# A two-MoE, one-attention kernel: weight loads, empty-slot writes, tile tables and row gathers rearranged

### What is the reference?

```python
x = x + 0.5 * moe(layernorm(x))        # x: 16 x 256 x 128, float32
x = x + local_attention(layernorm(x))  # 16 heads of 8, window +-16, token 0 global
x = x + 0.5 * moe(layernorm(x))

def moe(x):                            # 8 experts, top 2, hidden 512
    logits = xt @ Wr + br
    gate = softmax(where(top-2 mask, logits, -inf))
    h = relu(einsum('td,edh->teh', xt, W1) + b1)
    y = einsum('teh,ehd->ted', h, W2) + b2
    return einsum('ted,te->td', y, gate)
```

### Which lines change?

W1 is loaded on 128 partitions (its last row is then overwritten by b1, in a transfer that waits for W1 and is issued behind the other weight loads), and W1's last row comes to all 128 partitions by a broadcast DMA; the products and copies that spread it go. `pad` writes 9 blocks in place of 15 and is called for one expert per tile, behind that tile's load. The second MoE's tiles get two phases: the table of tiles 0 to 22 is made in the last attention step, after 15 batches are routed, the table of the others behind tile 1. `gather` has four buffers in place of two (they now lie in `xn`) and runs one step further ahead.

```diff
-    PHASES = (tuple(... for g in range(UNITS[0] - 1)) + (TILES,), (TILES,))
+    PHASES = (tuple(... for g in range(UNITS[0] - 1)) + (TILES,), (W[1] * TOPK * (UNITS[1] - 1) // SH - E + 1, TILES))
-    PAD_AT, TABLE_AT, REACHED_AT = 10, {0: 2, 4: 3}, 32
+    PAD_AT, TABLE_AT, REACHED_AT = (2, 4), ({0: 2, 4: 3}, {1: 1}), 32
-        yg = sb("yg", [P, 2, TOPK, UT, D])
+        b2f = sb("b2f", [2, E, D])
+        YG = 4
+        OWN = 2 * W[1] * TOPK * DW
+        yg = xn[:, :, :, :].rearrange("p n k c -> p (n k c)")[:, OWN:OWN + YG * TOPK * UT * D].rearrange(
+            "p (u k t d) -> p u k t d", u=YG, k=TOPK, t=UT)
...
-        def pad(sp, ffn):
+        def pad(sp, ffn, e):
...
-            for e in range(E):
-                n = 1 if e < E - 1 else E
-                for k in range(n):
+            for k in range(1 if e < E - 1 else 2):
...
-            sp.dma_start(w1f[0:D - 1, :, :], W1[:, 0:D - 1, :].rearrange("e d h -> d e h")).then_inc(w1_loaded, 16)
-            sp.dma_start(w1f[D - 1:D, :, :], b1[None, :, :]).then_inc(w1_loaded, 16)
-            sp.dma_start(w1_last[0:1, :, :], W1[:, D - 1:D, :].rearrange("e o h -> o e h")).then_inc(last_loaded, 16)
+            sp.dma_start(w1f[:, :, :], W1.rearrange("e d h -> d e h")).then_inc(w1_loaded, 16)
+            sp.dma_start(w1_last[:, :, :], W1[:, D - 1:D, :].rearrange("e o h -> o e h").broadcast_to([P, E, H])
+                         ).then_inc(last_loaded, 16)
             sp.dma_start(w2f[:, :, :, :], W2.rearrange("e (j p) d -> p e j d", p=P)).then_inc(w2_loaded, 16)
             for k, w in enumerate((Wq, Wk, Wv, Wo)):
                 sp.dma_start(wnat[:, k, :], w).then_inc(weights_loaded, 16)
+            sp.wait_ge(w1_loaded, 16)
+            sp.dma_start(w1f[D - 1:D, :, :], b1[None, :, :]).then_inc(b1_loaded, 16)
...
+            def pad_between(ffn, t):
+                e = t - PAD_AT[ffn]
+                if 0 <= e < E:
+                    if e == 0:
+                        sp.wait_ge(ends_done, ffn + 1)
+                    pad(sp, ffn, e)
...
             def less_last_row():
-                pool.wait_ge(w1_loaded, 16 * 2)
+                pool.wait_ge(w1_loaded, 16)
+                pool.wait_ge(last_loaded, 16)
                 for e in range(E):
-                    pool.wait_ge(last_spread, e + 1)
...
-                if fetch:
-                    gather(i + 2, par(i, odd))
+                if 0 < i + 3 < B:
+                    gather(i + 3)
...
             for u in range(2):
                 pool.wait_ge(rows_stored[u], 16 * ((TILES + 1 - u) // 2))
+            gather(0)
             batches(pool, attention_step)
...
-            def spread_last(experts):
-                for e in experts:
-                    act.wait_ge(last_full, e + 1)
-                    nc.scalar.copy(w1_last[0:D - 1, e, :], banks[6 + e % 2][0:D - 1, :]).then_inc(last_spread, 1)
...
             def high_weights(experts):
                 for e in experts:
+                    if e == 0:
+                        act.wait_ge(b1_loaded, 16)
                     act.wait_ge(w1_less, e + 1)
...
                     norms(i, par(i, odd), project, route)
+                if i == B + 1:
+                    count_tiles(1, 0)
+                    tile_table(1, 0)
...
-                    if ffn == 0 and t in TABLE_AT:
-                        tile_table(0, TABLE_AT[t])
+                    if t in TABLE_AT[ffn]:
+                        tile_table(ffn, TABLE_AT[ffn][t])
...
             batches(dve, attention_step)
-            count_tiles(1, 0)
+            count_tiles(1, 1)
             end_of_rows(1)
-            tile_table(1, 0)
             expert_tiles(1)
...
                 pe.wait_ge(table_done, tables_by(ffn, 0))
+                pe.wait_ge(slot_done, BASE[ffn] + UNITS[ffn])
...
-                nc.tensor.matmul(banks[6 + e % 2], ones_row[:, :], w1_last[0:1, e, :], start=True, stop=True
-                                 ).then_inc(last_full, 1)
```

More of the change, by code:

```diff
@@ L43, in macaron_kernel @@
     BASE = (0, UNITS[0])
-    PHASES = (tuple(W[0] * TOPK * (g + 1) // SH - E + 1 for g in range(UNITS[0] - 1)) + (TILES,), (TILES,))
+    PHASES = (tuple(W[0] * TOPK * (g + 1) // SH - E + 1 for g in range(UNITS[0] - 1)) + (TILES,), (W[1] * TOPK * (UNITS[1] - 1) // SH - E + 1, TILES))
     N_PHASES = UNITS[0]
-    PAD_AT, TABLE_AT, REACHED_AT = 10, {0: 2, 4: 3}, 32
+    PAD_AT, TABLE_AT, REACHED_AT = (2, 4), ({0: 2, 4: 3}, {1: 1}), 32
     RING = NT // (W[0] * TOPK)
@@ L72, in macaron_kernel @@
         w1s_all = sb("w1s_all", [P, P], F16)
-        ones_row = sb("ones_row", [1, P])
         b2hl = sb("b2hl", [P, E, D], F16)
@@ L115, in macaron_kernel @@
         y_at_i = sb("y_at_i", [P, TOPK, NT], I32)
+        run_last = sb("run_last", [1, 1])
         run_add, run, run_i = sb("run_add", [1, TILES]), sb("run", [1, TILES]), sb("run_i", [1, TILES], I32)
@@ L179, in macaron_kernel @@
         probT = w1f_flat[:, HG * NQ * 2 * QB:2 * HG * NQ * 2 * QB].rearrange("p (n a q) -> p n a q", a=2, q=QB)
-        b2f = yg[0:2, :, :, :, :].rearrange("p u k t d -> p (u k t d)").rearrange("p (e d) -> p e d", d=D)
         picked = prob[:, 0:TOPK * NT * E // (2 * QB), :].rearrange("p n (t e) -> p (n t) e", e=E)
@@ L210, in macaron_kernel @@
         w1_loaded, w2_loaded = sem("w1_loaded"), sem("w2_loaded")
-        last_loaded, last_full, last_spread = sem("last_loaded"), sem("last_full"), sem("last_spread")
+        last_loaded = sem("last_loaded")
+        b1_loaded = sem("b1_loaded")
         w1_less, wh_done, wl_done = sem("w1_less"), sem("wh_done"), sem("wl_done")
@@ L229, in macaron_kernel @@
         y_full, y_done = sem("y_full"), sem("y_done")
-        fetched, add_chain, added = [sem(f"fetched{u}") for u in range(2)], sem("add_chain"), sem("added")
+        fetched, add_chain, added = [sem(f"fetched{u}") for u in range(YG)], sem("add_chain"), sem("added")
         tagged, centred = sem("tagged"), sem("centred")
@@ L259, in macaron_kernel @@
         N_WEIGHT_LOADS = 4
-        N_CONSTS = 14
+        N_CONSTS = 13
         taken_reset, ends_done = sem("taken_reset"), sem("ends_done")
@@ L337, in rows_in @@
             return (xs, DW) if ffn else (x1, D)
-        def pad(sp, ffn):
-            starts = nc.values_load_multi_w_load_instructions(
-                pad_row[0:1, :], engines=(mybir.EngineType.SP,), min_val=0, max_val=E * REGION - SLOT_T)[1]
+        def pad(sp, ffn, e):
+            start = nc.values_load_multi_w_load_instructions(
+                pad_row[0:1, e:e + 1], engines=(mybir.EngineType.SP,), min_val=0, max_val=E * REGION - SLOT_T)[1][0]
             to, width = rows_in(ffn)
-            for e in range(E):
-                n = 1 if e < E - 1 else E
-                for k in range(n):
-                    sp.dma_start(to[bass.ds(starts[e] + k * SLOT_T, SLOT_T), :].rearrange("(s p) d -> p s d", p=P),
-                                 no_token[:, e, :, 0:width]).then_inc(padded, 16)
+            for k in range(1 if e < E - 1 else 2):
+                sp.dma_start(to[bass.ds(start + k * SLOT_T, SLOT_T), :].rearrange("(s p) d -> p s d", p=P),
+                             no_token[:, e, :, 0:width]).then_inc(padded, 16)
         @block.sync
@@ L396, in phase_ready @@
                         else:
+                            n = UNITS[1] - len(PHASES[1]) + p + 1
                             for u in range(2):
-                                sp.wait_ge(scattered[u], scattered_by(UNITS[1] + u, u))
+                                sp.wait_ge(scattered[u], scattered_by(n + (n + u) % 2, u))
                         if top == TILES:
-                            sp.wait_ge(padded, 16 * (2 * E - 1) * (ffn + 1))
+                            sp.wait_ge(padded, 16 * (E + 1) * (ffn + 1))
+            def pad_between(ffn, t):
[4 more added lines that the diff above has]
+                    pad(sp, ffn, e)
             def next_load(ffn, t):
                 if t < TILES:
-                    if ffn == 1 and t == 0:
-                        sp.wait_ge(ends_done, 2)
-                        pad(sp, 1)
                     phase_ready(ffn, t)
@@ L414, in _ @@
             for t in range(TILES):
-                if t == PAD_AT:
-                    sp.wait_ge(ends_done, 1)
-                    pad(sp, 0)
                 next_load(0, t + AHEAD)
+                pad_between(0, t)
                 store_rows(t)
@@ L421, in _ @@
                 next_load(1, t)
+                pad_between(1, t)
             for u in range(2):
@@ L469, in _ @@
             nc.gpsimd.memset(expert_step[:, 1:E], 1.0).then_inc(const_done, 1)
-            nc.gpsimd.memset(ones_row[:, :], 1.0).then_inc(const_done, 1)
             n = [0]
@@ L625, in scatter, with gather @@
                         ).then_inc(scattered[u] if ffn else group_scattered[m], 16)
-            def gather(m, u):
-                wait_some(pool, added, m - 1)
+            def gather(m):
+                u = m % YG
```

(25 more changed lines are left out.)

### What does the profiler show before the change?

One profiled execution on the slowest core, in us unless ns is written; L12 is line 12 of the kernel. 1 busy time (PEld: TensorE's weight loads), 2 busy tenths in 40 slices (PEclk: granted clock), 3 DMA queues, 4 the chain that ended last, 5 costly groups with the idle time before them and its releaser, 6 DMA issues.

```text
span 923.0 us, 25861 instructions
## 1 busy us (share of the span) xinstructions
PE 585.1 (63%) x9812; PEld 486.6 (53%) x9828; DVE 597.1 (65%) x1901; ACT 314.6 (34%) x763; POOL 428.2 (46%) x643
## 2 busy tenths in 40 slices
PE   2000653485999547777776778777776209999930
PEld 2000252384999435565655656565665207999930
DVE  7200067883677436788888888878887526888744
ACT  1000232242455223444444444444442104555510
POOL 8000477878000122366666566565645313666640
PEclk9999999998999877888999988888887658999975
DMA  3001211244233100000000000000000062333337
GB/s 104 26 26 60 72 46 58 66 127 138 76 90 86 50 13 14 14 25 23 27 26 25 22 25 26 25 23 22 24 16 26 12 110 65 88 89 87 90 98 205
DMA packets 68678, 51.69 MB, mean 56 GB/s; under 512 B 7662, under 2 KB 62190, under 8 KB 68560
## 3 DMA queue, kind: packets, MB, share of 16 engines
q1 hardware_dynamic: 59921, 32.27, 13.3%
q0 software_dynamic: 8640, 17.78, 6.1%
HBM read 25.28 MB, written 24.74 MB: 54 GB/s over the span
## 4 chain that ended last, share of the span: by engine, by line
PE 35%; DVE 29%; SPq 11%; DMA 8%; POOL 8%; issue 7%; ACT 1%; POOLq 0%; DVEq 0%
SPq L360 8%; POOL yg L633 5%; DMA yg<-expert_rows,y_at_i 5%; PE psum L1533 4%; PE psum L1555 4%; PE psum L1535 4%; PE psum L1534 4%; PE psum L1554 4%; PE psum L1556 4%; DVE krow L977 3%; PE psum L1463 3%; DVE mx L954 3%; DVE w1f L960 3%; DVE w1f L999 2%; DVE xres L1241 2%
## 5 line engine op out<-in xcount | busy, mean ns | idle before, releaser
L1187 DVE SCALAR_TENSOR_TENSOR rl<-psum,rh 128x512 f16<-128x512 f32 x156 | 104.9, 690 | 40.6 <-ACT rh L830 35.6
L1555 PE MATMUL psum<-w2l,rh 128*128 x624 | 116.5, 220 | 0.0
L1556 PE MATMUL psum<-w2h,rl 128*128 x624 | 116.5, 220 | 0.0
L1554 PE MATMUL psum<-w2h,rh 128*128 x624 | 114.2, 220 | 0.0
L830 ACT ACTIVATE rh<-psum 128x512 f16<-128x512 f32 x156 | 93.2, 597 | 48.4 <-PE psum L1535 44.2
L680 POOL DMA_INDIRECT result_rows<-ysb,y_row x78 | 75.5, 968 | 71.0 <-DVE ysb L1201 58.5
L1533 PE MATMUL psum<-gh,w1h 128*128 128x256 f16 x312 | 88.1, 282 | 13.0 <-DVE gl L1182 11.5
L1534 PE MATMUL psum<-gl,w1h 128*128 128x256 f16 x312 | 87.8, 282 | 0.0
L1535 PE MATMUL psum<-gh,w1l 128*128 128x256 f16 x312 | 87.7, 281 | 0.0
L622 POOL DMA_INDIRECT dispatch_rows<-xn,slot_i x64 | 64.2, 1003 | 38.8 <-ACT xn L816 20.4
L622 POOL DMA_INDIRECT first_rows<-xn,slot_i x64 | 70.8, 1106 | 20.9 <-issue 18.6
(11 more groups left out here) (244 smaller groups left out, 1543.3 us busy)
## 6 DMA issues: line engine op xcount, KB each, us to landing
xg<-dispatch_rows SPq DMA_DIRECT2D x39, 130.0 KB
xg<-first_rows SPq DMA_DIRECT2D x39, 128.0 KB
expert_rows<-ysb SPq DMA_DIRECT2D x39, 128.0 KB
xn<-result_rows SPq DMA_DIRECT2D x32, 128.0 KB, 2.8
xres<-in_L_attn_x_dram SPq DMA_DIRECT2D x4, 512.0 KB, 6.2
out_dram<-xres SPq DMA_DIRECT2D x4, 512.0 KB, 3.5
w1f<-in_L_ffn_W_dram SPq DMA_DIRECT2D x1, 2032.0 KB
dispatch_rows<-no_token SPq DMA_DIRECT2D x15, 130.0 KB, 5.2
```

What stands on the lines that cost most here:

```text
L1187: nc.vector.scalar_tensor_tensor(out=rl[:, u, 2 * h:2 * h + 2, :].rearrange("p j s -> p (j s)"), in0=z[2 * u + h], scalar=0.0, in1=rh[:, u ...
L1554: nc.tensor.matmul(o, rh[:, u, j, a], wh, start=False, stop=False)
L1555: nc.tensor.matmul(o, rh[:, u, j, a], wl, start=False, stop=False)
L1556: last = nc.tensor.matmul(o, rl[:, u, j, a], wh, start=False, stop=(j == HC - 1))
```

### How long did it take before?

| | before |
|---|---|
| time, median of 3 (lowest to highest) | 925.44 us (924.46 to 927.26) |
| the profiled execution: its time, its span | 924.76 us, 923.0 us |
| TensorE (PE) products, busy | 585.1 us, 63% |
| VectorE (DVE) | 597.1 us, 65% |
| GpSimd (POOL) | 428.2 us, 46% |
| ScalarE (ACT) | 314.6 us, 34% |
| granted TensorE clock, mean share of full | 0.884 |

### What happened to the run time?

Faster: a run takes 16.2% less time than it did.

The changed kernel takes 775.23 us (median of 4, 772.18 to 776.79) against 924.95 us before (median of 4): ratio 0.8379, 95% interval 0.8343 to 0.8416, so about 150 us less. That is outside the forecast range on the fast side (782 to 842 us).

The account below looks back on a forecast made before the run. The path was bound by slow weight loading, empty-slot writes, VectorE's wait for gathered rows in attention and the gap before the second experts. Gains 55 + 12 + 32 + 14 = 113 us take 925 to 812 us, range 782 to 842.

Parts of the forecast that it names:

- four stretches: Loading, empty-slot writes, attention's gathered rows and the gap before the second experts were to shorten by 55, 12, 32 and 14 us.
- W1's load: At the start, the 127-partition load hardly spreads over the DMA engines; the queue stands 74.71 us on the issue behind it.
- the price of the three 2 MB transfers: Loading: W1, its broadcast row and W2 take 30 to 52 us; high weights start at 45 to 66 us, gain 55.
- routing behind the high weights on ScalarE: Loading: all routing after the first group stands behind the high weights on ScalarE, which start only at 113.87 us.
- 2.08 us per attention step: Attention: VectorE idles this long a step for gathered rows; gathering a step ahead removes it, 16 times about 2, 32 us.
- The empty-slot writes: First experts: 15 in a row hold the next tile's load 8.68 us and TensorE stalls; nine, spread, should hide: 12 us.
- The gap ahead of the second experts: From routing's end to the second experts, writes and loads leave the path: about 18 us, less some 4 for the table: 14.
- The spreading products: Loading: the eight products spreading W1's last row go too, counted inside the 55 us of the loading stretch.
- the first term: Loading: high weights start 48 to 69 us earlier, taken as 55 us.
- The strongest way to the other side: Broadcast drains in 75 us, another engine bounds attention, extra table passes leave about 930 us; slower given chance 0.02.

### Why the prediction held in most of its mechanisms and missed in its size

The forecast was 812 us with a range of 782 to 842; measured were 775.23. It named four stretches that would shorten, and these four did, but two were sized too small, and in the first the path ran another way than it said.

- **Main cause of the outcome: W1's load.** Loading W1 in one transfer of 127 partitions ran on about one DMA engine of 16 (DMA share 0.07, 26 GB/s for 75 us) and held the queue behind it. On 128 partitions the engines are nearly all busy (0.94, 299 GB/s). With the 127-partition load alone put back the changed kernel took 848.56 us, 73 of the 150 us. The same 127 rows in two transfers of 112 and 15 partitions took 773.69 us, so the partition count of a transfer is what matters. The forecast read this rightly as a load that hardly spreads over the engines. The Trainium skill, in "DMA: Bandwidth & Descriptors", section "Why a DMA increments its semaphore by 16 and not by 1", says that the number of engines of a transfer is the largest, up to 16, that divides its slowest dimensions, and names 127 partitions as a case that puts everything on one. The trace agrees: 0.07.
- **The step that failed first: the price of the three 2 MB transfers.** The forecast gave each the time from issue to landing that it read before (about 10 us for x's 2 MB, 17.3 for W2's), added these up to 30 to 52 us, put the high weights at 45 to 66 us and took 55 us of gain. In the changed kernel the three landed one after another, 22.5 us after the first issue in all, about 7 us each at 299 GB/s, and the high weights started at 33.40 us. W2's 17.3 us before were no price of 2 MB: other transfers on the queue were unfinished, and the mean DMA share was 0.48 from 86 to 92 us, 0.71 to 99 and 0.19 to 106. Routing moved forward by 76.1 us; this term was 21 us too small.
- **A path that was another, without harm to the sum.** The forecast had routing behind the high weights on ScalarE. Before, it waited for the products that spread W1's last row (to 113.24 us), and these waited for the late last row; in the changed kernel it waited for VectorE, whose operations GpSimd's subtractions held up from 26.05 to 35.88 us, while ScalarE had the first high weights ready 8.22 us before it could go on. With the 127-partition load put back alone, where the subtractions come later, the same transposes of the second token group started at 33.98 us in place of 42.66: by these two rows the hold costs the loading an estimated 8.7 us, of which ScalarE's 8.22 us of standing idle is the most that could be won (not tried). The forecast had no term for it.
- **The second step that failed: 2.08 us per attention step.** The forecast took one attention step's VectorE wait for gathered rows and multiplied it by 16, 32 us. The waits were not alike: they add up to 41.0 us in 15 steps before, the longest 7.0. The attention gained 43.5 us. With the gather alone put back to one step less ahead the kernel took 824.62 us, 49 more, and the waits came back as 42.7 us. The order of events was as forecast: without the wait VectorE goes straight from the residual to the sum of the rows. TensorE's wait behind it, for the norm, shrank from 57.2 to 19.2 us, and the granted clock of the stretch rose from 0.86 to 0.90; how much of the 43.5 us is the clock was not separated.
- **The empty-slot writes**, 15 in a row that held up one tile's load, were given 12 us, and the first experts' stage shortened by 12.6: TensorE's one wait of 9.3 us for that load is gone, and the stage's mean granted clock rose from 0.96 to 1.00. **The gap ahead of the second experts** was given 18 us less 4 for the table made in two phases; the gap lost 20.4 us, and the second experts then took 3.4 us longer, 17.0 us net. Both terms fit the traces; neither part was tried alone.
- **The spreading products** were counted inside the first term and are worth nothing by themselves in the changed kernel: with the last row spread by products again it took 773.60 us against 775.23, within the intervals. They stand on the path for 14 us, but without them GpSimd's subtractions run back to back and hold VectorE up, and the first group is placed at 38.61 us in place of 38.51.
- **The strongest way to the other side**, the broadcast row draining as slowly as W1 had, did not come: the row landed on all partitions in 14.6 us.

The sum by terms: 76.1 + 12.6 + 43.5 + 17.0 = 149.2 us, against 55 + 12 + 32 + 14 = 113. Of the 36 us missed, 21.1 lie in the first term and 11.5 in the attention.

### What carries over to other kernels?

When a queue stands on an issue, read the DMA share of that stretch. Here it was 0.07, about one engine of 16, and the cure was the partition count of the transfer in flight (128, or 112 and 15, in place of 127), not fewer bytes. Take the price of a transfer from a stretch in which the engines are full (here 2 MB in 7.0 us), not from its time between issue and landing, which also counts what is unfinished ahead of it. Add up a wait over the whole stretch (the waits view) before multiplying one instance of it. Work that is taken off the path (here 14 us of products) may be worth nothing, if what then runs in its place ends at the same time.

### What did the runs show of the hardware beyond the forecast?

GpSimd's subtractions on SBUF hold VectorE up. While eight of them ran back to back (26.05 to 35.88 us), VectorE's operations, which take 0.17 to 0.25 us otherwise, took 1.2 to 1.3 us each, and only eight were done in those 10 us, about one for each subtraction; with gaps of about 0.4 us between the subtractions two or three passed at their usual length in each gap. The Trainium skill, in "Perfetto Trace Analysis", section "Optimizing Scalar/DVE Operations", says that the two engines share a read port of SBUF; these rows fit that, though no run here tells the port from another shared part.
